# Shared expert between the tower and the expert tiles, and a last stage on 24 tiles of 128 tokens

## The diff under test

The shared expert is computed in 12 blocks of 256 tokens (two tiles of 128): the first ones inside the last turn of the tower, the others around the building of the tile table and before the first tile. Its rows, scaled and with their bias, stay on chip in `ysh`. The last stage walks over the same 12 blocks instead of 16 pairs, with four gathers of 128 rows for each. Positions and gaps, which are laid out by sequence (96 rows), are brought to tiles of 128 by twelve small matmuls (`relay`) inside the tile stage; the residual goes through a new buffer in DRAM and comes back by tiles. The two inverse weights are computed at the start of the last stage. The order of GpSimd's queue becomes two blocks of gathers ahead, then pow and gathers in turn.

```diff
 MAXT = FIXED + MOST * BLOCK
 SURE = FIXED + LEAST * BLOCK
-RESULTS_AHEAD = 3
-RESULT_SEMS = 4
+RESULTS_BETWEEN = 2
+RESULT_SEMS = 2
+ROWS4, TILES3 = 4, 3
+NT = T // TILE
+NB = NT // G
...
         ring = [arena[:, i * CW:(i + 1) * CW] for i in range(TRING)]
 
 
-        er = arena[0:N, 0:PAIRS * G * TOPK * D].rearrange("p (a j d) -> p a j d", a=PAIRS, j=G * TOPK)
-        sh = sb("sh", [D, SC2, TN])
-        of = sb("of", [N, G, D])
-        hm1, hm2, rh, rh2, fn, fT, fh = x1, xs, x1h, xg, xa, xT, hid
-        fstat, fmv, fve, frstd = stat["x1"], mv["x1"], ve["x1"], rstd["x1"]
+        er = arena[:, 0:NT * TOPK * D].rearrange("p (a j d) -> p a j d", a=NB, j=G * TOPK)
+        sh = act_h[:, :, :].rearrange("p i (c n) -> p i c n", c=SC2)
+        of = sb("of", [128, G, D])
+        fh = vv_all[:, 4 * D:4 * D + FC * NBT].rearrange("p (c n) -> p c n", c=FC)
+        rh = [vv_all[:, (12 + 2 * i) * D:(14 + 2 * i) * D].rearrange("p (g d) -> p g d", g=G) for i in range(2)]
+        fT = prT_all[:, 8 * D:10 * D]
+        hm1 = prT_all[:, 10 * D:12 * D].rearrange("p (g d) -> p g d", g=G)
+        fn = gT_cols[:, 8 * D:10 * D].rearrange("p (g d) -> p g d", g=G)
+        fstat = sb("fstat", [128, G, 6])
+        fmv = sb("fmv", [128, G, 2])
+        fve = sb("fve", [128, G])
+        frstd = sb("frstd", [128, G])
 
 
...
+                gate(sp, s["res"], p + 1)
+                sp.dma_start(x_dram[bass.ds(p * TN, TN), :].rearrange("(g n) d -> n g d", g=G),
+                             pair_of(res, p)).then_inc(s["x_st"], 16)
...
+                if t == BLOCK:
+                    sp.wait_ge(s["x_st"], 16 * PAIRS)
+                    load(xr.rearrange("p j (g d) -> p (j g) d", g=G), x_dram.rearrange("(q r) d -> r q d", r=TILE),
+                         s["cleared"])
...
-            def gather_results(p):
-                for j in range(G * TOPK):
-                    c = p * G * TOPK + j
+            def gather_results(j):
+                for c in range(G * TOPK):
+                    q = j * G * TOPK + c
                     pool.indirect_dma_start(
-                        er[:, p, j, :], None, eo_dram,
-                        bass.IndirectOffsetOnAxis(ap=places[:, c:c + 1].bitcast(U32), axis=0),
-                        bounds_check=MAXT * TILE - 1, oob_is_err=False).then_inc(s[f"er{p % RESULT_SEMS}"], 16)
-
-            def rstd_last(p):
-                pool.wait_ge(s["fve"], p + 1)
-                pool.tensor_tensor(frstd[:, :], fve[:, :], neghalf[:, 0:G], ALU.pow).then_inc(s["frstd"], 1)
+                        er[:, j, c, :], None, eo_dram,
+                        bass.IndirectOffsetOnAxis(ap=places[:, q:q + 1].bitcast(U32), axis=0),
+                        bounds_check=MAXT * TILE - 1, oob_is_err=False).then_inc(s[f"er{j % RESULT_SEMS}"], 16)
+
+            def rstd_last(j):
+                pool.wait_ge(s["fve"], j + 1)
+                pool.tensor_tensor(frstd[:, :], fve[:, :], fhalf[:, :], ALU.pow).then_inc(s["frstd"], 1)
 
             pool.wait_ge(s["places"], 1)
             for r in range(BLOCK):
                 gate(pool, s_st[of_ring((0, r), ROWS_AHEAD)], (blocks + (uses((0, r), ROWS_AHEAD) - 1)) * 16)
-            for p in range(RESULTS_AHEAD):
-                gather_results(p)
-            for p in range(PAIRS):
-                rstd_last(p)
-                if p + RESULTS_AHEAD < PAIRS:
-                    gather_results(p + RESULTS_AHEAD)
+            for j in range(NB + RESULTS_BETWEEN):
+                if j >= RESULTS_BETWEEN:
+                    rstd_last(j - RESULTS_BETWEEN)
+                if j < NB:
+                    gather_results(j)
...
+            def silu_shared(j):
+                if j == 0:
+                    act.wait_ge(s["cleared"], 16)
+                    act.preload_act_table(ACT.Silu)
+                act.wait_ge(s["sh_ps"], j + 1)
+                if j >= 2:
+                    act.wait_ge(s["ys"], j - 1)
+                for c in range(SC2):
+                    last = act.activation(sh[:, j % 2, c, :], big[j % 2][:, c * NBT:(c + 1) * NBT], ACT.Silu,
+                                          bias=bs1[:, c:c + 1])
+                last.then_inc(s["sh"], 1)
+
+            def silu_some(p, first, past):
+                if known(p) and p == PAIRS - 1:
+                    for j in range(first, past):
+                        silu_shared(j)
+
...
+                at(n, 4, silu_some, 0, 2)
...
+            for j in range(2, NB):
+                silu_shared(j)
...
+            act.wait_ge(s["gaps_t"], 1)
+            act.preload_act_table(ACT.Exp)
+            act.activation(gap_e[:, :], gaps_t[:, :], ACT.Exp, scale=1.0 / TEMP).then_inc(s["gap_e"], 1)
+            act.preload_act_table(ACT.Silu)
...
+            def shared_rows(j):
+                dve.wait_ge(s["ys"], j + 1)
+                dve.scalar_tensor_tensor(ysh[:, j, :].rearrange("p (g d) -> p g d", g=G),
+                                         [b_s, b_qk][j % 2][:, 0:NBT].rearrange("p (g d) -> p g d", g=G), SHARED,
+                                         bs2q[:, :].unsqueeze(1).to_broadcast([128, G, D]), ALU.mult, ALU.add)\
+                    .then_inc(s["ysh"], 1)
+
+            def shared_some(p, first, past):
+                if known(p) and p == PAIRS - 1:
+                    for j in range(first, past):
+                        shared_rows(j)
 
...
                 at(n, 2, xa_norm)
+                at(n, 4, shared_some, 0, 1)
                 at(n, 4, route)
...
+                at(n, 4, shared_some, 1, 2)
                 at(n, 4, ranks)
...
+            for j in range(2, 9):
+                shared_rows(j)
             dve.wait_ge(s["idrows"], 16)
             dve.tensor_copy(idf, idrows).then_inc(s["idf"], 1)
             dve.wait_ge(s["ids_t"], 1)
             dve.tensor_copy(iall, b_o[:, 0:MAXT]).then_inc(s["iall"], 1)
 
+            for j in range(9, NB):
+                shared_rows(j)
             ch.link(dve.tensor_tensor(base[:, :], tend[:, :], ntf[:, :], ALU.subtract))
...
+            def take_relaid():
+                dve.wait_ge(s["relaid"], 1)
+                dve.tensor_scalar(
+                    places[:, :].rearrange("p (m a k) -> p a m k", a=TILES3, k=TOPK),
+                    b_y[:, 0:NT * TOPK].rearrange("p (a m k) -> p a m k", a=TILES3, k=TOPK), 1.0, None, ALU.mult)\
+                    .then_inc(s["places"], 1)
+                dve.tensor_copy(gaps_t[:, :].rearrange("p (m a) -> p a m", a=TILES3),
+                                b_y[:, NT * TOPK:NT * (TOPK + 1)].rearrange("p (a m) -> p a m", a=TILES3))\
+                    .then_inc(s["gaps_t"], 1)
+
+            def add_fbf2(i):
+                if i == 0:
+                    dve.wait_ge(s["cleared"], 32)
+                for j in range(3 * i, 3 * i + 3):
+                    v = xr[:, j, :].rearrange("p (g d) -> p g d", g=G)
+                    dve.tensor_tensor(v, v, rows["fbf2"][:, :].unsqueeze(1).to_broadcast([128, G, D]), ALU.add)
...
-                if t == BLOCK + PAIRS:
-                    ch.wait()
-                    dve.tensor_scalar(places[:, :], slotf[:, :], 1.0, None, ALU.mult).then_inc(s["places"], 1)
+                if t == RELAY + 2:
+                    take_relaid()
+                if RELAY + 4 <= t < RELAY + 8:
+                    add_fbf2(t - RELAY - 4)
...
+            def mixture(j):
+                dve.wait_ge(s[f"er{j % RESULT_SEMS}"], 16 * G * TOPK * (j // RESULT_SEMS + 1))
+                for k, (src, dst) in enumerate([(ysh[:, j, :].rearrange("p (g d) -> p g d", g=G), hm1), (hm1, hm)]):
+                    for g in range(G):
+                        last = dve.scalar_tensor_tensor(dst[:, g, :], er[:, j, TOPK * g + k, :],
+                                                        wts[:, G * j + g, k:k + 1], src[:, g, :], ALU.mult, ALU.add)
+                    ch.link(last)
+                    ch.wait()
                 for g in range(G):
                     last = dve.bn_stats(fstat[:, g, :], hm[:, g, :])
-                ch2.link(last)
-                ch2.gate()
+                ch.link(last)
+                ch.gate()
                 for g in range(G):
                     last = dve.bn_aggr(fmv[:, g, :], fstat[:, g, :])
-                ch2.link(last)
-                ch2.wait()
+                ch.link(last)
+                ch.wait()
                 dve.tensor_scalar(fve[:, :], fmv[:, :, 1], EPS, None, ALU.add).then_inc(s["fve"], 1)
-                ch2.link(dve.tensor_tensor(rh2[:, :, :], hm[:, :, :],
-                                           res[:, bass.ds(p, 1), :, :].rearrange("p a g d -> p (a g) d"), ALU.add))
-                dve.wait_ge(s["frstd"], p + 1)
+                ch.link(dve.tensor_tensor(rh[j % 2], hm[:, :, :], xr[:, j, :].rearrange("p (g d) -> p g d", g=G),
+                                          ALU.add))
+                dve.wait_ge(s["frstd"], j + 1)
+                if j:
+                    dve.wait_ge(s["fT_ps"], j)
```

(165 more changed lines are left out.)

148 lines of the change are left out of this document (57 added, 91 removed), and 2 rows, old and new, of the table s.

## What the kernel has to compute

```python
h = _ln(x, ln1_g, ln1_b).reshape(T, D)                # T = 32*96 = 3072, D = 128
vals, idx = jax.lax.top_k(softmax(h @ Wr @ codebook.T / TEMP), 2)
w = vals / jnp.sum(vals, axis=-1, keepdims=True)      # combine: w at idx, else 0
eh = silu(jnp.einsum('td,edf->tef', h, W1) + b1)      # hidden 512
eo = jnp.einsum('tef,efd->ted', eh, W2) + b2
moe = jnp.einsum('te,ted->td', combine, eo)
shared = (silu(h @ Ws1 + bs1) @ Ws2 + bs2) * 0.25     # hidden 256
hmoe = moe + shared
f = _ln(hmoe, ffln_g, ffln_b)
f = silu(f @ Wf1 + bf1) @ Wf2 + bf2                   # hidden 512
return x + hmoe + f
```

## Where the time went without the edit

| | before |
|---|---|
| time, median of 3 | 992.18 us |
| profiled execution, its own time | 995.57 us |
| its span | 993.7 us |
| first tile gathered / first tile on TensorE | 689.35 / 694.71 us |
| first result gather | 869.02 us |
| TensorE busy, whole span | 819.7 us (82%) |
| GpSimd busy, whole span | 368.0 us (37%) |
| TensorE granted clock, 646 to 669, 669 to 692, 702 to 850 us | 0.65, 0.50, 0.99 |
| TensorE granted clock, 869 to 885, 885 to 968, 968 to 993.7 us | 0.69, 0.94, 1.00 |

### One profiled run, no edit

The page is one execution under the profiler, slowest core; times in us unless marked ns, Lnnn a source line. Parts: engine busy times, 40 slices in busy tenths (PEclk is TensorE's granted clock), DMA queues, the critical chain, the costliest instruction groups (busy, mean ns, idle before and its releaser), DMA issues. The chain is left out here.

```text
span 993.7 us, 22991 instructions
## 1 busy us (share of the span) xinstructions
PE 819.7 (82%) x7425; PEld 629.7 (63%) x7425; DVE 710.1 (71%) x2294; ACT 645.5 (65%) x1507; POOL 368.0 (37%) x436
## 2 busy tenths in 40 slices
PE   2276899988998998899898899850999999937777
PEld 1044565755665665566575576540999999937667
DVE  4188998999999999999999984641384333326665
ACT  3157898898888888888888875620455666513433
POOL 7700112123223133233232223534545545176762
PEclk9578998999999999999999997965899999978999
DMA  8800000000000000000000000007999949611111
GB/s 200 169 1 2 1 2 9 2 10 9 1 7 8 8 0 8 8 0 8 8 0 8 9 3 7 18 9 259 345 333 339 375 151 331 233 36 42 40 46 28
DMA packets 50941, 76.28 MB, mean 77 GB/s; under 512 B 10017, under 2 KB 36728, under 8 KB 50880
## 3 DMA queue, kind: packets, MB, share of 16 engines
q1 hardware_dynamic: 42992, 67.54, 20.5%
q0 software_dynamic: 7888, 7.99, 4.1%
HBM read 64.18 MB, written 13.66 MB: 78 GB/s over the span
## 5 line engine op out<-in xcount | busy, mean ns | idle before, releaser
L827 DVE TENSOR_TENSOR arena<-qT,b_qk 128x2304 f32<-128x2304 f32 x128 | 323.6, 2540 | 9.0 <-remote 7.2
L580 ACT ACTIVATE arena<-arena 128x2304 f32<-128x2304 f32 x128 | 271.5, 2121 | 62.4 <-DVE arena L827 43.2
L1286 PE MATMUL b_s<-arena,apad 128*32 128x192 f32 x3072 | 173.5, 355 | 48.3 <-ACT p L589 24.4
L1286 PEld LDWEIGHTS b_s<-arena,apad 128*32 128x32 f32 x3072 | 94.6, 116 | 113.8 <-issue 52.1
L687 ACT ACTIVATE act_h<-big,arena 128x128 f32<-128x128 f32 x336 | 95.8, 368 | 99.6 <-PE big L1556 74.6
L477 POOL TENSOR_TENSOR pr<-pr,rs 96x384 f32<-96x384 f32 x64 | 52.6, 823 | 287.1 <-DVE rs L977 286.7
L623 ACT ACTIVATE pr<-pr,mx 96x96 f32<-96x96 f32 x256 | 92.5, 366 | 26.4 <-DVE mx L970 26.4
L1556 PE MATMUL big<-hbT,arena 128*128 128x128 f32 x672 | 93.1, 283 | 3.5 <-DVE hbT L1167 2.3
L1556 PEld LDWEIGHTS big<-hbT,arena 128*128 128x128 f32 x672 | 84.1, 197 | 6.3 <-DVE hbT L1167 4.3
L553 POOL DMA_INDIRECT arena<-eo_dram,places x64 | 63.6, 994 | 36.9 <-DMA eo_dram<-gT 19.2
L1167 DVE TENSOR_SCALAR hbT<-b_t,cols 128x128 f32<-128x128 f32 x84 | 34.3, 408 | 58.1 <-PE b_t L1549 37.0
(11 more groups left out here) (210 smaller groups left out, 1579.5 us busy)
## 6 DMA issues: line engine op xcount, KB each, us to landing
arena<-in_wpack SPq DMA_DIRECT2D x84, 578.0 KB
eo_dram<-gT SPq DMA_DIRECT2D x84, 64.0 KB
tok_dram<-tn SPq DMA_DIRECT2D x32, 96.0 KB
eo_dram<-act_h SPq DMA_DIRECT2D x1, 2560.0 KB
out<-of SPq DMA_DIRECT2D x16, 96.0 KB
tab_dram<-tid_now,slot_now POOLq DMA_INDIRECT x64
arena<-eo_dram,places POOLq DMA_INDIRECT x64
prT<-tok_dram,vv POOLq DMA_INDIRECT x52
```

Of the source, the lines that this page charges most:

```text
L580: act.activation(v, v, ACT.Tanh).then_inc(s["tanh"], 1)
L827: dve.tensor_tensor(ring[c % TRING].rearrange("p (x m n) -> p x m n", m=CQ, n=N), qv.unsqueeze(3).to_broadcast([D, SPLIT * QG, CQ, N]), kv ...
L1286: last = pe.matmul(b_s[32 * a:32 * a + 32, 0:SPLIT * N], apad[:, 31 - line:63 - line], t[:, :, a, m, :], start=(line == 0), stop=(line == ...
```

## Measured

New time over old: 0.9696, so faster.

The changed kernel takes 962.94 us (median; 956.91 to 968.76) beside 992.2 us (988.88 to 1001.36) for the kernel before on the same chip: ratio 0.9696, 95% interval 0.9658 to 0.9734, so about 3.0% faster. The profiled execution took 963.43 us with a span of 961.6 us, against a span of 993.7 us before.

A forecast was written before the change was run, and what follows sets the result against it. The prediction took GpSimd's gathers to bound the last stage. From 992 us it took 30 for that stage and added 5 for the passage and the tiles: 967 us, 956 to 981 in 8 of 10 cases.

The forecast's parts named there:

- The gather's price: Last stage, GpSimd: a gather of 128 rows hardly costs more than one of 96, 1.30 us against 1.27 us apart.
- the estimate: Last stage: 76 us on GpSimd, 4 us filling and 15 us tail, 95 us in all, about 30 less.
- The 4 us of filling: Last stage: 4 us lost while the pipeline fills.
- The tail: End of the last stage: 15 us behind the last gather.
- GpSimd bounds the stage: Last stage: GpSimd sets the pace, four gathers 1.27 us apart and one pow per pair of rows, period 6.23 us.
- the shared expert's leaving buys nothing by itself: Last stage: the shared expert's matmuls leave, but TensorE does not set the pace, so that alone buys nothing.
- as late as was said: Passage from tower to tiles: the shared expert does not all fit VectorE's 13.55 us hole; first tile 3 to 7 us later.
- The warmer start: Start of the tile stage: TensorE enters the tiles warmer, which gives back about 2 us.
- The relay cost: Tile stage: twelve small matmuls and the extra VectorE work cost the tiles about 2 us.
- The way to a slower end: Last stage: TensorE stays at its lower clock, stage 145 us, kernel 1016 us; chance of a slower kernel 0.03.
- the passage and the tiles: From tower through tile stage: later first tile, warmer TensorE and relay together add 5 us.

## Afterwards

### Why the prediction was right

**The main cause.** The kernel went from 992.2 to 962.9 us (ratio 0.9696, 0.9658 to 0.9734) because the last stage fell from 124.7 to 84.1 us: it is paced by the gathers that GpSimd issues one after the other, and 48 gathers of 128 rows take the place of 64 of 96 rows. Fewer gathers and pows make 21.7 of the 40.5 us. Two runs show that the gathers set the stage. With the larger tiles alone, the shared expert still in the last stage, the stage took 87.6 us and the kernel 965.4 us (ratio 0.9707, 0.9656 to 0.9759), nearly the whole gain. With 12 gathers added to the changed kernel, one per block, whose rows nothing reads, the stage grew by 18.3 us to 102.5 us, and the period of a block from 5.95 to 7.27 us. The larger tiles come with other changes of the last stage (two blocks of gathers ahead instead of three pairs, an addition of 0.42 us less on VectorE for each pair); what these bring by themselves was not tried.

**The gather's price was read rightly.** The prediction took 1.30 us for a gather of 128 rows from one in the tile stage. Measured, the starts of two result gathers with nothing between lie 1.31 us apart at the median, where gathers of 96 rows lie 1.27 us apart: a third more rows for 3% more time. The Trainium skill, "DMA: Bandwidth & Descriptors", section "Rules for kernel authors", says: "Coalesce into one large transfer; under 64 KB you're paying mostly overhead". An estimate by that rule is that a gather of 48 KB (96 rows of 512 B) and one of 64 KB (128 rows) cost about the same. The trace agrees, with these 1.27 and 1.31 us, for GpSimd's time to issue; the rule speaks of the transfer, whose time is not compared here.

**The stage came out 11 us shorter than the estimate.** It was put at 76 us on GpSimd, 4 us while the pipeline fills and 15 us of tail, 95 us in all; measured, 84.1 us. Two terms were mis-sized. GpSimd's is 6 us too long: from the first gather to the end of the last it took 69.5 us. A pow was put at 1.1 us, but between two gathers it lengthens the distance of their starts by only 0.6 us (1.93 against 1.31 us), and two of the 12 pows come behind the last gather, in the tail. The 4 us of filling did not come at all: with two blocks of gathers ahead, the first pow stood ready and waited for nothing. The tail, 14.6 us from the end of the last gather, was as estimated.

**"GpSimd bounds the stage" was only partly true of the kernel before.** From its first to its last gather, 90.0 of 103.7 us are gathers and pows at their shortest distances; 13.7 us are waits, since its pows waited for VectorE (the waits' view names 12.3 us of them; the rest of its 21.6 us belongs to two pows behind the last gather). The period of 6.23 us that the prediction took is one without a wait; with the waits the periods average 6.81 us. After the change these waits are 0.2 us. So the 40.5 us that the stage lost are 21.7 us of fewer gathers and pows, 13.5 us of waits, and 5.35 us of shorter tail. The prediction's sentence that the shared expert's leaving buys nothing by itself failed: with it left out of the kernel before, the waits ahead of the last gather fell from 12.3 to 1.3 us, the stage took 112.2 us, 12.5 less, and the kernel 990.97 beside 996.98 us (ratio 0.9931, 0.9895 to 0.9967). TensorE did not set the pace, but the shared expert's result stood in VectorE's chain ahead of each pow, and GpSimd waited for that chain. The two parts do not add: 12.5 us alone, but only 3.4 us once the tiles are larger, and nothing in the kernel's time (0.9707 without the shared expert's move, 0.9696 with it). With the larger tiles alone only 2.6 of the 12.3 us of waits were left, and VectorE had time to spare, as it waited 15.7 us in all for GpSimd's pows; which part of that change took the other waits away was not isolated.

**The first tile came as late as was said, but for another reason, and not in every run.** The prediction put the first tile 3 to 7 us later, because the shared expert would not all fit into a wait of 13.55 us on VectorE. The first tile's copy did come 3.7 us later behind its gather. But all of it fits: a block took 1.76 us there, not 2.2 to 3.9, with TensorE granted its full clock (1.00 from 675 to 684 us). With all blocks put ahead of the identifiers, their cast still waited 0.42 us for its DMA, and the first tile's copy came 5.96 us behind its gather, as before the change (5.88). The delay comes from the three blocks that the change leaves behind the identifiers, and most of it from a wait of 3.2 us on VectorE ahead of the copy that the trace gives to no instruction. With a fifth gather in the last stage, and the same program up to there, that wait came behind the first copy, which then came only 6.71 us behind its gather at 686.78; VectorE's timeline in that kernel:

```profile
693.49 0.40 DVE L1218 TENSOR_SCALAR hbT<-b_t,cols 128x128 f32<-128x128 f32 x1
698.12 0.41 DVE L1218 TENSOR_SCALAR hbT<-b_t,cols 128x128 f32<-128x128 f32 x1 [4.24 <-remote]
```

From the first tile's gather to the copy of tile 26 it was 63.3 us before the change, 67.0 after, and 64.4 us in that run: the order costs 1.2 to 3.7 us, by where the wait falls.

**The warmer start did not give 2 us back.** TensorE waited 4.44 us for the first tile's copy and came into the tiles at the lower level; this is its timeline in the changed kernel:

```profile
695.04 0.33 PE L1666 MATMUL b_t<-ident,prT 128*128 128x128 f32 x1 [0.28 <-issue]
699.81 2.05 PE L1673 MATMUL big<-hbT,arena 128*128 128x128 f32 x8 [4.44 <-DVE hbT L1214]
```

The same product takes 1.06 us at full clock. From the first copy to that of tile 26 the two kernels take the same, 57.4 us.

**The relay cost 2.9 to 4.5 us, not 2.** Its small matmuls take 2.9 us, and in the changed kernel's profile TensorE ran slower behind them, at a granted clock of 0.54 from 759.8 to 763.4 us: the next products took 1.82 and 1.92 us instead of 1.06. In three other runs with the relay in the same place the clock did not fall, and the tiles around it took 10.5 us instead of 12.1 (7.6 before). With the relay moved behind the last tile, they took 7.8 us; but the first result gather then came 1.65 us later behind the last tile, and the kernel showed no measurable gain (ratio 0.9687, 0.964 to 0.9735, beside 0.9696).

**The way to a slower end did not happen.** It held that TensorE, with less to do, stays at its lower clock in the last stage. It did so in the first block (3.37 us for the product of eight matmuls, with TensorE idle for 14.6 us ahead of its first transposes) and fell back for a few us in two later ones (3.32 and 3.11 us); nine of the 12 products took 1.99 us, and from 889 to 947 us the granted clock was 0.91. GpSimd's period did not grow where the product was slow: 5.90 us from the pow at 917.39 to the one at 923.29, around the product of 3.32 us.

**The sum.** Forecast: -30 us for the stage, +5 for the passage and the tiles, 967 us. Measured between the profiles: -40.5 and +8.4, -32.1 us (-29.3 between the medians). Both terms were too small in size, and the errors partly cancel, so that the total came within 4 us of the measured 962.9 is in part luck. With a fifth gather, and the same program up to the last stage, the way from the tower's last slots to the stage was 5.5 us longer than before, against 7.9 us in the changed kernel's profile.

### What to carry to other kernels

Where one engine issues indirect gathers one by one, count them: a gather of a full 128 rows cost hardly more than one of 96, so larger tiles with fewer gathers buy time in proportion. An engine that paces a stage can still wait for others in it: take the sum of its own shortest steps from the stage's length, and what is left is what shorter work elsewhere can buy, so it cannot be counted in full beside a change of the pacing engine's own work. Work moved into a wait is free only as far as it lands there; what stays behind the event that ends the wait is on the path. Here the move of the shared expert brought nothing that the kernel's time shows.

### What the runs showed of the hardware

- TensorE's clock fell without a gap in its work. In the changed kernel the products right behind the relay's 24 records of 16 and 8 columns took 1.82 and 1.92 us instead of 1.06, though TensorE had been busy all along; the granted clock was 1.00 from 757.2 to 759.8 us and 0.54 from 759.8 to 763.4. It did not always happen: with the tiles alone, with the shared expert ahead of the identifiers, and with the fifth gather, the first product behind the same relay took 1.14 us and the next ones 1.06. What decides it stays open. TensorE's timeline with the tiles alone:

```profile
756.95 1.41 PE L1638 MATMUL b_y<-slotf,shift_eye 96*128 96x16 f32 x12
758.21 1.48 PE L1643 MATMUL b_y<-gaps,shift_eye 96*128 96x8 f32 x12
759.55 1.14 PE L1659 MATMUL big<-hbT,arena 128*128 128x128 f32 x8
...
760.64 1.06 PE L1670 MATMUL b_qk<-arena,act_h 128*128 128x128 f32 x8
```

- VectorE has a wait of 3.2 to 4.2 us with no instruction of the kernel as its releaser, near the first tiles, in the changed kernel and in four variants of it. Where it falls differs: ahead of the last shared block (3.19 us, the changed kernel), of the first copy of a tile's result (3.42 us, with the whole shared expert ahead of the identifiers), or of the second tile's copy (4.24 us, with the fifth gather, though the program up to there is the changed kernel's). The weights of the experts are then being loaded: from 688 to 699 us the DMA share was 1.03 and 404 GB/s. The trace shows no packet of its two instruction queues during any of these five waits. What the wait is was not tried and stays open.
